# Six of eight experts' down projections with the weights standing and the tokens moving, and the result turned back

## Chip, core and metric

One core of a Trainium2 chip. The metric is the device time of one launch in microseconds (us), lower is better. Engines: TensorE (PE; its weight loads are PEld), VectorE (DVE), ScalarE (ACT), GpSimd (POOL), and SyncE (SP), which only issues transfers here.

## The reference, cut to what matters

The layer is a linear attention on 2048 tokens of 128 channels, and behind it a mixture of eight experts, each taking up to 307 tokens (`cap`). The change lies in the last five lines.

```python
probs = softmax(xf @ gate_w.T + gate_b)              # T = 2048 tokens, NE = 8 experts
topw, topi = top_k(probs, 2)
wm = where(routed, w_te, -1.0)
sel_w, sel_idx = top_k(wm.T, cap)                    # cap = int(1.2 * 2048 / 8) = 307
xg = xf[sel_idx]
h = gelu(einsum('ecd,edh->ech', xg, w1) + b1)        # 128 -> 512 channels
out = einsum('ech,ehd->ecd', h, w2) + b2             # 512 -> 128 channels
weighted = out * sel_w[..., None]
of = zeros((T, D)).at[sel_idx].add(weighted)
```

## The kernel before

It has three stages: the attention image by image (to about 46 us of the traced execution), the choice of tokens (to about 86 us), and the experts (to about 145 us), with a closing of sums and output behind them. The change is in the experts' stage. All is float32 there. Every engine runs its own list of instructions in order; between engines there are only counters (semaphores) that one raises and another waits for.

An expert `e` has 307 tokens, in three chunks of 128, 128 and 51 (`CHUNKS`, so `NC` is 3 and `LAST` is 2). The short chunks of two experts share one tile; the odd expert's lies in partitions 64 to 114. The steps for one expert:

- **gather** (GpSimd, L462 and L467): an indirect transfer for each full chunk from the DRAM array `table` to `xg`, whose storage is the tile `kv`. For an even expert a third one brings the short chunks of both experts of its pair. So an even expert has three gathers and an odd one two.
- **tokens_in** (TensorE, L1110): three transposes of `xg` into PSUM. VectorE copies the result to `xgT` (L857); for experts 0 and 1 ScalarE does (L575).
- **up** (TensorE, L1116): four products 128x307 (each is two instructions in the trace), then four Gelu evictions to `hid` by ScalarE (L589).
- **down** (TensorE, L1132): for each token chunk four products with the tokens as standing weights and `w2_sb` moving, 12 products or 24 instructions. Two PSUM banks take turns, so from the third chunk on each chunk waits for VectorE to have read the one two before it.
- **weigh_bias and tokens_out** (VectorE, L867 to L871 and L881): the bias times the routing weight goes to `wb2`, then one operation per chunk takes PSUM times the routing weight plus `wb2`, to `y` (storage: the tile `q_work`) or `y_tail`.
- **put** (GpSimd, L480 and L488): an indirect transfer for each full chunk of `y` to the DRAM array `parts`, and for each pair (and for experts 6 and 7 each by itself) one for the short chunks.

TensorE's list is: up(e), tokens_in(e+1), down(e). GpSimd's list is the loop at L505:

```python
for e in range(E):
    if e + 2 < E:
        pool.wait_ge(h_done, HC * (e + 1))
        gather_expert(e + 2)
    put(e)
```

So it is gather(2), put(0), gather(3), put(1) and so on to gather(7), put(5), put(6), put(7). When the last put has landed (`put_end`), SyncE loads the second half of the parts (L341), VectorE adds them and the output goes out.

Of the kernel before, what the change touches and what calls it, by code (L numbers as in the profile page):

```python
# [12 lines left out]
ALU = mybir.AluOpType  # L13
# [3 lines left out]
P = 128  # L17
# [9 lines left out]
def build(nc, x, w_qkv, q_gamma, q_beta, k_gamma, k_beta, gate_w, gate_b, w1, b1, w2, b2, out):  # L27
# [10 lines left out]

    LAST, HALF = NC - 1, P // 2
    assert CHUNKS[LAST][1] <= HALF and E % 2 == 0  # L40
    TE = NT * E
# [33 lines left out]
    with ExitStack() as ctx:  # L75
        def sb(name, shape, dt=F32):
            return ctx.enter_context(nc.sbuf_tensor(name, shape, dt))

        def sem(name):
            return ctx.enter_context(nc.semaphore(name))  # L80
# [6 lines left out]
        gate_bias = sb("gate_bias", [P, E])  # L87
        b1_rows = sb("b1_rows", [E * HC, P])
        b2_sb = sb("b2_sb", [P, E, C])
        w1_sb = sb("w1_sb", [C, E, HID])  # L90
# [65 lines left out]
        gateT = sb("gateT", [C, E])  # L156
        b1T = sb("b1T", [P, E * HC])
        logit = sb("logit", [P, NT, E])
# [48 lines left out]
        hid = sb("hid", [P, 2, HC, CAP])  # L207
        wb2 = sb("wb2", [P, 2, NC, C])
        y = q_work[:, :, :].rearrange("p a t -> p (a t)")[:, 0:E * LAST * C].rearrange(
            "p (e n c) -> p e n c", e=E, n=LAST)  # L210
# [12 lines left out]
        ps_x = banks[0]  # L223
        ps_ys = [banks[5], banks[7]]
        ps_grids = [banks[6], banks[4], banks[7]]
        ps_indexes = [banks[3], banks[5], banks[6]]
# [11 lines left out]
        cols_T, cols_ready, eps_ready = sem("cols_T"), sem("cols_ready"), sem("eps_ready")  # L238
        gate_T, b1T_done = sem("gate_T"), sem("b1T_done")
        var_ready, std_ready, rstd_ready = sem("var_ready"), sem("std_ready"), sem("rstd_ready")  # L240
# [14 lines left out]
        pair_gathered = [sem(f"pair_gathered{g}") for g in range(E // 2)]  # L255
        gathered = [sem(f"gathered{e}") for e in range(E)]
        xgT_done, xgT_ready, h_done, h_ready, y_done, y_ready = (
            sem("xgT_done"), sem("xgT_ready"), sem("h_done"), sem("h_ready"), sem("y_done"), sem("y_ready"))
# [26 lines left out]
        def tail_of(e):  # L285
            return (E // 2, 0) if e == E - 1 else (e // 2, e % 2 * HALF)

        def group_of(e):
            return next((e0, e1) for e0, e1 in GROUPS if e0 <= e < e1)
# [15 lines left out]
        def _(sp):  # L308
            for n, (b0, b1_) in enumerate(X_PARTS):
# [9 lines left out]
            sp.dma_start(b1_rows[:, :], b1.rearrange("e (c p) -> (e c) p", p=P)).then_inc(b_in, 16)  # L319
# [3 lines left out]
            sp.dma_start(b2_sb[:, :, :].rearrange("p e c -> p (e c)"),  # L323
                         b2.rearrange("e c -> (e c)").partition_broadcast(P)).then_inc(b_in, 16)
            sp.wait_ge(zeros_ready, 1)
# [22 lines left out]
        def _(pool):  # L348
# [123 lines left out]
            def put(e):  # L472

                done = put_last if e == E - 1 else put_early
                if e == 0:
                    pool.wait_ge(cleared, 64)
                for c in range(LAST):
                    at = e % 2 * LAST + c
                    pool.wait_ge(y_ready, NC * e + c + 1)
                    pool.indirect_dma_start(  # L480
                        out=parts, out_offset=bass.IndirectOffsetOnAxis(
                            ap=xg_rows[:, e // 2, at, C + E + e:C + E + e + 1], axis=0),
                        in_=y[:, e, c, :], in_offset=None).then_inc(done, 16)
                if e % 2 == 1 or e == E - 2:
                    tail, _ = tail_of(e)
                    n = HALF if e >= E - 2 else P
                    pool.wait_ge(y_ready, NC * (e + 1))
# [25 lines left out]
        def _(act):  # L513
# [68 lines left out]
            for e in range(E):  # L582
                if e == 1:
                    tokens_in(1)
                for c in range(HC):
                    act.wait_ge(h_done, HC * e + c + 1)
                    if e >= 2 and c == 0:
                        act.wait_ge(y_done, NC * (e - 1))
                    act.activation(hid[:, e % 2, c, :], ps_h[c][:, 0:CAP], ACT.Gelu,  # L589
                                   bias=b1T[:, e * HC + c:e * HC + c + 1]).then_inc(h_ready, 1)  # L590

        @block.vector
        def _(dve):
# [140 lines left out]
            def beside_counts(r):  # L734
# [21 lines left out]
                if r == 8:  # L756
                    dve.wait_ge(b1T_done, 1)
                    dve.tensor_copy(b1T[:, :], ps_T[:, 0:E * HC])

# [93 lines left out]
            def tokens_in(e):  # L853
# [3 lines left out]
                dve.tensor_copy(xgT[:, e % 2, :], ps_x[:, 0:CAP]).then_inc(xgT_ready, 1)  # L857

            def weigh_bias(e):
                at, last = e % 2 * HALF, CHUNKS[LAST][1]  # L860
                tail = slice(at, at + last)
                mine = slice(e % 2 * LAST, (e % 2 + 1) * LAST)
                dve.wait_ge(xgT_done, e + 1)
                if e >= 2:
                    dve.wait_ge(y_ready, NC * (e - 1))
                slot_of, to = tail_of(e)
                dve.tensor_copy(tail_rows[to:to + last, slot_of:slot_of + 1],  # L867
                                xg_rows[tail, e // 2, 2 * LAST, C + E + e:C + E + e + 1])
                dve.tensor_tensor(wb2[:, e % 2, 0:LAST, :], b2_sb[:, e, :].unsqueeze(1).broadcast_to([P, LAST, C]),
                                  xg[:, e // 2, mine, C + e:C + e + 1].broadcast_to([P, LAST, C]), ALU.mult)  # L870
                link(dve.tensor_scalar(wb2[tail, e % 2, LAST, :], b2_sb[tail, e, :], xg[tail, e // 2, 2 * LAST, C + e:C + e + 1],  # L871
                                       None, ALU.mult))

            def tokens_out(e):
                for c, (_, n) in enumerate(CHUNKS):
                    at = e % 2 * HALF if c == LAST else 0
                    own = slice(at, at + n)
                    dve.wait_ge(y_done, NC * e + c + 1)
                    slot_of, to = tail_of(e)
                    target = y[:, e, c, :] if c < LAST else y_tail[to:to + n, slot_of, :]  # L880
                    dve.scalar_tensor_tensor(target, ps_ys[(NC * e + c) % 2][own, 0:C],  # L881
                                             xg_chunk(e, c)[:, C + e:C + e + 1], wb2[own, e % 2, c, :],
                                             ALU.mult, ALU.add).then_inc(y_ready, 1)
# [14 lines left out]
            copy_index(2)  # L898
            dve.wait_ge(b_in, 32)
            weigh_bias(0)  # L900
            tokens_out(0)
            weigh_bias(1)
# [16 lines left out]
        def _(pe):  # L919
# [121 lines left out]

            pe.wait_ge(b_in, 32)
            pe.transpose(ps_T[:, 0:E * HC], b1_rows[:, :], ident[0:E * HC, 0:E * HC]).then_inc(b1T_done, 1)
            keep_warm(ps_kv, 20)
# [74 lines left out]
            def up(e):  # L1119
                pe.wait_ge(xgT_ready, e + 1)  # L1120
                for c in range(HC):
                    up_chunk(e, c)

            def down_chunk(e, k):
                if NC * e + k >= 2:
                    pe.wait_ge(y_ready, NC * e + k - 1)
                at, n = CHUNKS[k]
                y_at = e % 2 * HALF if k == LAST else 0
                for c in range(HC):
                    if k == 0:  # L1130
                        pe.wait_ge(h_ready, HC * e + c + 1)
                    ins = pe.matmul(ps_ys[(NC * e + k) % 2][y_at:y_at + n, 0:C], hid[:, e % 2, c, at:at + n],  # L1132
                                    w2_sb[:, e, c, :], start=(c == 0), stop=(c == HC - 1))
                ins.then_inc(y_done, 1)

            def down(e):
                for k in range(NC):
                    down_chunk(e, k)

# [40 lines left out]
```

## Time and profile before

| | |
|---|---|
| median of 3 runs | 160.53 us (159.89 to 160.65) |
| profiled execution | 159.06 us, of which the span of the trace is 157.3 us |
| busy over the span | PE 77%, DVE 54%, ACT 33%, POOL 46% |
| experts' stage, from gather(2) to the last put | 91.82 to 144.84 us |

The span is what the trace covers; 1.8 us of the profiled execution lie around it. In a row of the timeline the first number is the start in us, the second the duration, then come engine, line, operation, output and inputs, and how many like it were merged. What stands in brackets is the idle time of the engine ahead of the row, and what ended it.

### The profile page before, as it was taken

What the parts mean: (1) busy time and instruction counts of PE and PEld (TensorE: products, weight loads), DVE (VectorE), ACT (ScalarE), POOL (GpSimd) and SP (SyncE); (2) the same over time, 40 slices, a digit from 0 to 9 for tenths busy, and PEclk for the clock granted to TensorE, in tenths of its full rate; (3) what the DMA queues carried; (4) which work ended last, traced back from release to release, by engine and by line L of the source; (5) the groups of instructions that cost most, each with busy time, mean ns of one, the idle gap of its engine ahead of it and who ended that gap; (6) DMA issues with size and microseconds to landing.
All of it is one profiled execution on the core that took longest, in us unless ns stands there. A gap on an engine that the chain in (4) does not pass through costs nothing.

```text
span 157.3 us, 2498 instructions
## 1 busy us (share of the span) xinstructions
PE 121.4 (77%) x855; PEld 92.0 (59%) x855; DVE 85.0 (54%) x332; ACT 52.1 (33%) x141; POOL 71.6 (46%) x124
## 2 busy tenths in 40 slices
PE   6799999998786785779876899949695996994000
PEld 2377999997752443335665587838474885873000
DVE  1567789776769889877771114134113231534362
ACT  3399777661169900000000335031404050450000
POOL 7984365458350000003067047747764775456100
PEclk9999999999999779999975599999999699999555
DMA  4569999500000000072002001102220211115697
GB/s 116 141 173 401 308 298 396 242 0 4 0 0 0 6 0 0 0 223 81 19 19 54 25 19 54 54 33 54 55 55 29 52 53 45 33 46 167 179 273 224
DMA packets 15596, 15.46 MB, mean 98 GB/s; under 512 B 1816, under 2 KB 12224, under 8 KB 15584
## 3 DMA queue, kind: packets, MB, share of 16 engines
q1 hardware_dynamic: 14240, 12.45, 25.4%
q0 software_dynamic: 1344, 2.86, 6.6%
q8 instruction: 7, 0.11, 0.3%
q14 instruction: 5, 0.04, 0.1%
HBM read 9.67 MB, written 5.64 MB: 97 GB/s over the span
## 4 chain that ended last, share of the span: by engine, by line
PE 42%; issue 25%; ACT 11%; DMA 7%; another core or an unknown queue 5%; POOL 3%; DVE 3%; SPq 3%; POOLq 0%; DVEq 0%
PE bank L1132 13%; PE bank L1116 10%; PE bank L947 4%; ACT rows L570 4%; DMA xb<-parts 3%; ACT hid L589 2%; PE bank L974 2%; PE bank L987 2%; DMA vecs<-in_L_conv_k_beta_dram 2%; PE bank L977 2%; PE bank L942 2%; DMA parts<-y_tail,tail_rows 2%; PE bank L960 1%; PE bank L1004 1%
## 5 line engine op out<-in xcount | busy, mean ns | idle before, releaser
L1132 PE MATMUL bank<-w_sb,hid 128*128 128x128 f32 (+1 forms) x192 | 27.4, 296 | 4.9 <-ACT hid L589 3.7
L589 ACT ACTIVATE hid<-bank,b1T 128x307 f32<-128x307 f32 x32 | 15.7, 517 | 37.5 <-PE bank L1116 27.2
L1132 PEld LDWEIGHTS bank<-w_sb,hid 128*128 128x128 f32 (+1 forms) x192 | 23.7, 178 | 7.4 <-DVE y_tail L881 3.8
L462 POOL DMA_INDIRECT kv<-table,index x16 | 16.7, 1042 | 14.6 <-DVE index L851 5.4
L924 PE MATMUL bank<-warm_rhs 128*128 128x512 bf16 x76 | 21.3, 413 | 1.4 <-POOL warm_rhs L358 1.4
L1116 PE MATMUL bank<-xgT,w_sb 128*128 128x307 f32 x64 | 20.2, 461 | 0.6 <-ACT xgT L575 0.6
L480 POOL DMA_INDIRECT parts<-q_work,kv x16 | 16.0, 1000 | 9.3 <-DVE q_work L881 5.1
L881 DVE SCALAR_TENSOR_TENSOR q_work<-bank,kv,wb 128x128 f32<-128x128 f32 x16 | 5.6, 351 | 21.9 <-PE bank L1132 20.8
L1116 PEld LDWEIGHTS bank<-xgT,w_sb 128*128 128x128 f32 x64 | 12.4, 204 | 6.0 <-issue 2.9
L493 POOL DMA_INDIRECT w_h<-table,first_rows x1 | 1.2, 1190 | 27.4 <-DMA table<-rows 27.4
L1051 PEld LDWEIGHTS bank<-hits,ones 128*128 128x128 bf16 x160 | 6.1, 101 | 12.6 <-DVE hits L780 10.0
L1051 PE MATMUL bank<-hits,ones 128*128 128x56 bf16 x160 | 7.4, 197 | 7.2 <-DVE hits L780 7.2
L438 POOL TENSOR_TENSOR att<-att,xb 128x256 f32<-128x256 f32 x8 | 5.8, 726 | 12.9 <-DVE xb L665 12.9
L575 ACT ACTIVATE xgT<-bank 128x307 f32<-128x307 f32 x2 | 0.8, 424 | 32.4 <-issue 32.4
L924 PEld LDWEIGHTS bank<-warm_rhs 128*128 128x128 bf16 x76 | 6.8, 103 | 7.6 <-POOL warm_rhs L358 1.4
L947 PE MATMUL bank<-w_c,xT 128*128 128x256 f32 x32 | 8.4, 386 | 0.3 <-ACT kv L557 0.3
L881 DVE SCALAR_TENSOR_TENSOR y_tail<-bank,kv,wb 51x128 f32<-51x128 f32 x8 | 2.8, 350 | 10.0 <-remote 5.0
L488 POOL DMA_INDIRECT parts<-y_tail,tail_rows x5 | 5.4, 1078 | 4.8 <-DVE y_tail L881 4.2
L947 PEld LDWEIGHTS bank<-w_c,xT 128*128 128x128 f32 x32 | 5.9, 190 | 1.9 <-ACT kv L557 1.1
L1078 PE MATMUL bank<-oh_tok,oh_maj 128*64 128x24 f16 (+1 forms) x48 | 5.9, 279 | 1.2 <-DVE oh_maj L829 1.2
L1110 PE MATMUL bank<-ident,kv 128*128 128x128 f32 (+1 forms) x24 | 5.0, 286 | 2.5 <-DMA kv<-table,index 1.3
L857 DVE COPY xgT<-bank 128x307 f32<-128x307 f32 x6 | 2.9, 478 | 7.0 <-issue 7.0
(197 smaller groups left out, 237.6 us busy)
## 6 DMA issues: line engine op xcount, KB each, us to landing
w_sb<-in_L_ffn_w_dram SPq DMA_DIRECT2D x1, 2048.0 KB, 10.6
parts<-zeros SPq DMA_DIRECT2D x4, 512.0 KB, 7.8
table<-rows SPq DMA_DIRECT2D x1, 1152.0 KB, 5.9
x_sb<-parts SPq DMA_DIRECT2D x4, 256.0 KB, 3.0
xb<-parts SPq DMA_DIRECT2D x4, 256.0 KB, 4.3
out_dram<-att SPq DMA_DIRECT2D x4, 256.0 KB, 2.5
x_sb<-in_x_dram SPq DMA_DIRECT2D x1, 512.0 KB, 4.6
b_sb<-in_L_ffn_b_dram SPq DMA_DIRECT2D x1, 512.0 KB, 18.1
```

The costliest lines, as they stand in the source:

```text
L438: pool.tensor_tensor(x1[:, img(b), :], att[:, img(b), :], xb[:, img(b), :], ALU.add).then_inc(x1_ready, 1)
L462: pool.indirect_dma_start(out=xg_chunk(e, c), out_offset=None, in_=table, in_offset=bass.IndirectOffsetOnAxis(ap=index[:, index_at(e, c):i ...
L480: pool.indirect_dma_start(out=parts, out_offset=bass.IndirectOffsetOnAxis(ap=xg_rows[:, e // 2, at, C + E + e:C + E + e + 1], axis=0), in_ ...
L570: act.activation(rows[:, t, 0:C], x1[:, t, :], ACT.Identity, bias=shift2[:, t:t + 1], scale=rstd2[:, t:t + 1]).then_inc(x2_ready, 1)
L589: act.activation(hid[:, e % 2, c, :], ps_h[c][:, 0:CAP], ACT.Gelu, bias=b1T[:, e * HC + c:e * HC + c + 1]).then_inc(h_ready, 1)
L881: dve.scalar_tensor_tensor(target, ps_ys[(NC * e + c) % 2][own, 0:C], xg_chunk(e, c)[:, C + e:C + e + 1], wb2[own, e % 2, c, :], ALU.mult, ...
L924: pe.matmul(bank[:, 0:width], warm_rhs[:, 0:P], warm_rhs[:, 0:width], start=True, stop=True)
L947: ins = pe.matmul(ps_kv[:, i * 2 * C:(i + 1) * 2 * C], xT[:, t * P:(t + 1) * P], w_c[:, C:3 * C], start=True, stop=True)
L1051: ins = pe.matmul(ps_cnt[:, 0:CAND * E], ones16[:, :], hits[:, r % 2, :, t, :], start=(t == 0), stop=(t == NT - 1))
L1078: ins = pe.matmul(ps_grids[g][0:MAJ * m, 0:CM * m], majors[:, :, t], minors[:, :, t], start=(t == 0), stop=(t == NT - 1))
L1116: pe.matmul(ps_h[c][:, 0:CAP], w1_sb[:, e, c * P:(c + 1) * P], xgT[:, e % 2, :], start=True, stop=True).then_inc(h_done, 1)
L1132: ins = pe.matmul(ps_ys[(NC * e + k) % 2][y_at:y_at + n, 0:C], hid[:, e % 2, c, at:at + n], w2_sb[:, e, c, :], start=(c == 0), stop=(c == ...
```

## The change

For experts 0 to 5 (`TURNED = E - 2` is 6) the down projection keeps the weights `w2_sb` standing and moves all 307 tokens: four products 128x307 into one bank. The result lies channels by tokens, so ScalarE can add the bias while it copies the bank to `yT`; TensorE turns `yT` back with three transposes (`turn`; for odd experts the short chunk is a plain product with the identity, L1176 of the changed kernel), and VectorE multiplies by the routing weights, both full chunks in one operation. Experts 6 and 7 stay as they were. `turn(e-1)` stands in TensorE's list behind `tokens_in(e+1)`, one round later than the down projection that it finishes.

```diff
+            def down_turned(e):
+                if e >= 1:
+                    pe.wait_ge(yT_ready, e)
+                for c in range(HC):
+                    pe.wait_ge(h_ready, HC * e + c + 1)
+                    ins = pe.matmul(ps_yT[:, 0:CAP], w2_sb[:, e, c, :], hid[:, e % 2, c, :],
+                                    start=(c == 0), stop=(c == HC - 1))
+                ins.then_inc(yT_done, 1)
+            def turn(e):
+                pe.wait_ge(yT_ready, e + 1)
+                if e >= 1:
+                    pe.wait_ge(y_ready, 2 * e)
+                for k, (at, n) in enumerate(CHUNKS):
+                    y_at = e % 2 * HALF if k == LAST else 0
+                    block = ps_turned[y_at:y_at + n, k * C:(k + 1) * C]
+                    if y_at == 0:
+                        ins = pe.transpose(block, yT[:, e % 2, at:at + n], ident[:, :])
+                    else:
+                        ins = pe.matmul(block, yT[:, e % 2, at:at + n], ident[:, :], start=True, stop=True)
+                ins.then_inc(y_done, 1)
...
                 up(e)
                 if e + 1 < E:
                     tokens_in(e + 1)
+                if 1 <= e <= TURNED:
+                    turn(e - 1)
                 down(e)
...
+                if e < TURNED:
+                    act.wait_ge(yT_done, e + 1)
+                    if e >= 2:
+                        act.wait_ge(y_done, e - 1)
+                    act.activation(yT[:, e % 2, :], ps_yT[:, 0:CAP], ACT.Identity,
+                                   bias=bT[:, E * HC + e:E * HC + e + 1]).then_inc(yT_ready, 1)
...
+            def turned_out(e):
+                at, last = e % 2 * HALF, CHUNKS[LAST][1]
+                slot_of, to = tail_of(e)
+                dve.wait_ge(y_done, e + 1)
+                dve.tensor_tensor(y[:, e, :, :], ps_turned[:, 0:LAST * C].rearrange("p (n c) -> p n c", c=C),
+                                  main_weight(e), ALU.mult).then_inc(y_ready, 1)
+                dve.tensor_scalar(y_tail[to:to + last, slot_of, :], ps_turned[at:at + last, LAST * C:NC * C],
+                                  xg_chunk(e, LAST)[:, C + e:C + e + 1], None, ALU.mult).then_inc(y_ready, 1)
...
             for e in range(1, E):
+                tail_to(e)
+                if e >= TURNED:
+                    weigh_bias(e)
                 if e + 1 < E:
                     tokens_in(e + 1)
-                tokens_out(e)
-                if e + 1 < E:
-                    weigh_bias(e + 1)
+                if e - 1 < TURNED:
+                    turned_out(e - 1)
+                if e >= TURNED:
+                    tokens_out(e)
```

At the start one small transfer of `b2` joins those of SyncE, and the broadcast of `b2` shrinks from eight experts to two. GpSimd's list is what it was, instruction for instruction; only the counts of `y_ready` that its puts wait for are written in another way.

TensorE, from up(2) to the start of up(3), before:

```order
L1116 MATMUL bank<-xgT,w_sb 128x307 [waits h_ready] x3
L1110 MATMUL bank<-ident,kv 128x128 [waits xgT_ready,pair_gathered1,gathered3]
L1110 MATMUL bank<-ident,kv 128x128
L1110 MATMUL bank<-ident,kv 128x51
L1132 MATMUL bank<-w_sb,hid 128x128 [waits h_ready,y_ready]
L1132 MATMUL bank<-w_sb,hid 128x128 [waits h_ready] x3
L1132 MATMUL bank<-w_sb,hid 128x128 [waits y_ready]
L1132 MATMUL bank<-w_sb,hid 128x128 x3
L1132 MATMUL bank<-w_sb,hid 51x128 [waits y_ready]
L1132 MATMUL bank<-w_sb,hid 51x128 x3
L1116 MATMUL bank<-xgT,w_sb 128x307 [waits h_ready,xgT_ready]
```

The same place in the changed kernel, where L1143 is tokens_in(3), L1174 and L1176 are turn(1), and L1162 is down(2):

```order
L1149 MATMUL bank<-xgT,w_sb 128x307 [waits h_ready] x3
L1143 MATMUL bank<-ident,kv 128x128 [waits xgT_ready,pair_gathered1,gathered3]
L1143 MATMUL bank<-ident,kv 128x128
L1143 MATMUL bank<-ident,kv 128x51
L1174 MATMUL bank<-ident,yT 128x128 [waits y_ready,yT_ready]
L1174 MATMUL bank<-ident,yT 128x128
L1176 MATMUL bank<-ident,yT 51x128
L1162 MATMUL bank<-hid,w_sb 128x307 [waits h_ready,yT_ready]
L1162 MATMUL bank<-hid,w_sb 128x307 [waits h_ready] x3
L1149 MATMUL bank<-xgT,w_sb 128x307 [waits h_ready,xgT_ready]
```

What makes y(1) ready for VectorE was, before, down(1), one round earlier in the list; now it is turn(1), which stands behind tokens_in(3) and that one's wait for `gathered3`.

GpSimd in the changed kernel from gather(2) on, where L474 and L479 are gathers and L492 and L500 puts:

```order
L474 DMA kv<-table,index 128x144 [waits index_ready,h_done]
L474 DMA kv<-table,index 128x144 [waits index_ready]
L479 DMA kv<-table,index 128x144 [waits index_ready]
L492 DMA parts<-q_work,kv 21120x128 [waits y_ready,cleared]
L492 DMA parts<-q_work,kv 21120x128 [waits y_ready]
L474 DMA kv<-table,index 128x144 [waits index_ready,h_done]
L474 DMA kv<-table,index 128x144 [waits index_ready]
L492 DMA parts<-q_work,kv 21120x128 [waits y_ready] x2
L500 DMA parts<-y_tail,tail_rows 21120x128 [waits y_ready]
```

Nothing moved here: gather(2), put(0), gather(3), put(1), as before.

## Rows read from the trace of the kernel before

**Rows 1.** The page: busy time of each engine; the chain by line.
```profile
PE 121.4 (77%) x855; PEld 92.0 (59%) x855; DVE 85.0 (54%) x332; ACT 52.1 (33%) x141; POOL 71.6 (46%) x124
...
PE bank L1132 13%; PE bank L1116 10%; PE bank L947 4%; ACT rows L570 4%; DMA xb<-parts 3%; ACT hid L589 2%; PE bank L974 2%; PE bank L987 2%; DMA vecs<-in_L_conv_k_beta_dram 2%; PE bank L977 2%; PE bank L942 2%; DMA parts<-y_tail,tail_rows 2%; PE bank L960 1%; PE bank L1004 1%
```

**Rows 2.** Waits of GpSimd, 79 to 147 us: total, times, longest.
```profile
POOL parts L480 <- DVE q_work L881: 5.1, 4, 1.9
...
POOL parts L488 <- DVE y_tail L881: 4.2, 3, 1.9
```

**Rows 3.** Timeline of GpSimd in the experts' stage.
```profile
91.82 0.94 POOL L462 DMA_INDIRECT kv<-table,index  x1 [4.92 <-PE bank L1116]
...
94.31 0.95 POOL L467 DMA_INDIRECT kv<-table,index  x1 [0.30 <-issue]
...
105.30 1.08 POOL L488 DMA_INDIRECT parts<-y_tail,tail_rows  x1 [1.87 <-DVE y_tail L881]
106.68 0.99 POOL L462 DMA_INDIRECT kv<-table,index  x1 [0.30 <-issue]
...
109.23 0.94 POOL L467 DMA_INDIRECT kv<-table,index  x1 [0.30 <-issue]
...
113.08 0.99 POOL L462 DMA_INDIRECT kv<-table,index  x1 [0.30 <-issue]
...
144.84 1.21 POOL L488 DMA_INDIRECT parts<-y_tail,tail_rows  x1 [0.30 <-issue]
```

**Rows 4.** Windows view of GpSimd from gather(2) to the last put: busy us, instructions.
```profile
91.82:144.84 53.02, 34.63 (x36) 0.97 0.19 54
```

**Rows 5.** Timeline of TensorE in the experts' stage.
```profile
86.17 0.93 PE L1110 MATMUL bank<-ident,kv 128*128 128x128 f32 x3 [1.27 <-DMA kv<-table,index]
...
94.87 2.34 PE L1116 MATMUL bank<-xgT,w_sb 128*128 128x307 f32 x8
97.05 0.57 PE L1110 MATMUL bank<-ident,kv 128*128 128x128 f32 x3
...
100.54 2.33 PE L1116 MATMUL bank<-xgT,w_sb 128*128 128x307 f32 x8
...
108.81 2.34 PE L1116 MATMUL bank<-xgT,w_sb 128*128 128x307 f32 x8
112.36 0.60 PE L1110 MATMUL bank<-ident,kv 128*128 128x128 f32 x3 [1.21 <-issue]
112.90 3.06 PE L1132 MATMUL bank<-w_sb,hid 128*128 128x128 f32 x24
...
140.31 3.16 PE L1132 MATMUL bank<-w_sb,hid 128*128 128x128 f32 x24
```

**Rows 6.** Timeline of VectorE in the same stage.
```profile
101.81 0.35 DVE L881 SCALAR_TENSOR_TENSOR q_work<-bank,kv,wb 128x128 f32<-128x128 f32 x1 [2.53 <-PE bank L1132]
104.66 0.36 DVE L881 SCALAR_TENSOR_TENSOR y_tail<-bank,kv,wb 51x128 f32<-51x128 f32 x1 [2.50 <-remote]
...
113.06 0.48 DVE L857 COPY xgT<-bank 128x307 f32<-128x307 f32 x1 [2.83 <-issue]
```

**Rows 7.** Timeline of ScalarE in the same stage.
```profile
87.14 0.43 ACT L575 ACTIVATE xgT<-bank 128x307 f32<-128x307 f32 x1 [32.42 <-issue]
...
95.70 2.07 ACT L589 ACTIVATE hid<-bank,b1T 128x307 f32<-128x307 f32 x4 [3.28 <-issue]
104.70 1.74 ACT L589 ACTIVATE hid<-bank,b1T 128x307 f32<-128x307 f32 x4 [6.94 <-remote]
```

**Rows 8.** VectorE's PSUM product of 128x256 elements: ns min/median/max.
```profile
L662 DVE TENSOR_TENSOR att<-bank,kq_rstd x8: 424/425/425, 18.3 to 41.9; 128x256 f32<-128x256 f32 x8
```

**Rows 9.** Windows view: PE, PEld, DVE, ACT, POOL busy, granted clock, DMA, GB/s.
```profile
86.00:87.00 1.00, 0.83 (x3) 0.47 (x3) 0.00 (x0) 0.00 (x0) 0.90 (x1) 0.50 0.26 74
...
145.00:146.00 1.00, 0.00 (x0) 0.00 (x0) 0.94 (x2) 0.00 (x0) 1.00 (x1) 0.71 0.20 66
146.00:147.00 1.00, 0.00 (x0) 0.00 (x0) 0.03 (x1) 0.00 (x0) 0.05 (x1) 0.50 0.21 51
```

More of the change, by code:

```diff
@@ L39, in build @@
     LAST, HALF = NC - 1, P // 2
+    TURNED = E - 2
     assert CHUNKS[LAST][1] <= HALF and E % 2 == 0
@@ L87, in build @@
         gate_bias = sb("gate_bias", [P, E])
-        b1_rows = sb("b1_rows", [E * HC, P])
-        b2_sb = sb("b2_sb", [P, E, C])
+        b_rows = sb("b_rows", [E * HC + E, P])
+        b2_sb = sb("b2_sb", [P, E - TURNED, C])
         w1_sb = sb("w1_sb", [C, E, HID])
@@ L156, in build @@
         gateT = sb("gateT", [C, E])
-        b1T = sb("b1T", [P, E * HC])
+        bT = sb("bT", [P, E * HC + E])
         logit = sb("logit", [P, NT, E])
@@ L208, in build @@
         wb2 = sb("wb2", [P, 2, NC, C])
+        yT = sb("yT", [C, 2, CAP])
         y = q_work[:, :, :].rearrange("p a t -> p (a t)")[:, 0:E * LAST * C].rearrange(
@@ L224, in build @@
         ps_ys = [banks[5], banks[7]]
+        ps_yT = banks[5]
+        ps_turned = banks[6]
         ps_grids = [banks[6], banks[4], banks[7]]
@@ L286, in tail_of, with written @@
             return (E // 2, 0) if e == E - 1 else (e // 2, e % 2 * HALF)
+        def written(e, c):
+            if e < TURNED:
+                return 2 * e + (1 if c < LAST else 2)
+            return 2 * TURNED + NC * (e - TURNED) + c + 1
         def group_of(e):
@@ L587, in _ @@
                     if e >= 2 and c == 0:
-                        act.wait_ge(y_done, NC * (e - 1))
+                        act.wait_ge(yT_done, e - 1)
                     act.activation(hid[:, e % 2, c, :], ps_h[c][:, 0:CAP], ACT.Gelu,
-                                   bias=b1T[:, e * HC + c:e * HC + c + 1]).then_inc(h_ready, 1)
+                                   bias=bT[:, e * HC + c:e * HC + c + 1]).then_inc(h_ready, 1)
+                if e < TURNED:
+                    act.wait_ge(yT_done, e + 1)
[3 more added lines that the diff above has]
+                                   bias=bT[:, E * HC + e:E * HC + e + 1]).then_inc(yT_ready, 1)
         @block.vector
@@ L756, in beside_counts @@
                 if r == 8:
-                    dve.wait_ge(b1T_done, 1)
-                    dve.tensor_copy(b1T[:, :], ps_T[:, 0:E * HC])
+                    dve.wait_ge(bT_done, 1)
+                    dve.tensor_copy(bT[:, :], ps_T[:, 0:E * HC + E])
             for r, (half, shift) in enumerate(ROUNDS):
@@ L857, in tokens_in, with tail_to, main_weight @@
                 dve.tensor_copy(xgT[:, e % 2, :], ps_x[:, 0:CAP]).then_inc(xgT_ready, 1)
+            def tail_to(e):
+                at, last = e % 2 * HALF, CHUNKS[LAST][1]
+                slot_of, to = tail_of(e)
+                dve.wait_ge(xgT_done, e + 1)
+                dve.tensor_copy(tail_rows[to:to + last, slot_of:slot_of + 1],
+                                xg_rows[at:at + last, e // 2, 2 * LAST, C + E + e:C + E + e + 1])
+            def main_weight(e):
+                return xg[:, e // 2, e % 2 * LAST:(e % 2 + 1) * LAST, C + e:C + e + 1].broadcast_to([P, LAST, C])
             def weigh_bias(e):
@@ L861, in weigh_bias @@
                 tail = slice(at, at + last)
[L862 to L865, printed above, removed]
-                slot_of, to = tail_of(e)
[L867 to L872, printed above, removed]
+                dve.tensor_tensor(wb2[:, e % 2, 0:LAST, :], b2_sb[:, e - TURNED, :].unsqueeze(1).broadcast_to([P, LAST, C]),
+                                  main_weight(e), ALU.mult)
+                link(dve.tensor_scalar(wb2[tail, e % 2, LAST, :], b2_sb[tail, e - TURNED, :],
+                                       xg[tail, e // 2, 2 * LAST, C + e:C + e + 1], None, ALU.mult))
+            def turned_out(e):
+                at, last = e % 2 * HALF, CHUNKS[LAST][1]
+                slot_of, to = tail_of(e)
+                dve.wait_ge(y_done, e + 1)
[3 more added lines that the diff above has]
+                                  xg_chunk(e, LAST)[:, C + e:C + e + 1], None, ALU.mult).then_inc(y_ready, 1)
             def tokens_out(e):
@@ L877, in tokens_out @@
                     own = slice(at, at + n)
-                    dve.wait_ge(y_done, NC * e + c + 1)
+                    k = NC * (e - TURNED) + c
+                    dve.wait_ge(y_done, TURNED + k + 1)
                     slot_of, to = tail_of(e)
                     target = y[:, e, c, :] if c < LAST else y_tail[to:to + n, slot_of, :]
-                    dve.scalar_tensor_tensor(target, ps_ys[(NC * e + c) % 2][own, 0:C],
+                    dve.scalar_tensor_tensor(target, ps_ys[k % 2][own, 0:C],
                                              xg_chunk(e, c)[:, C + e:C + e + 1], wb2[own, e % 2, c, :],
@@ L1040, in _ @@
                     gate(s - 5)
-            pe.wait_ge(b_in, 32)
-            pe.transpose(ps_T[:, 0:E * HC], b1_rows[:, :], ident[0:E * HC, 0:E * HC]).then_inc(b1T_done, 1)
+            pe.wait_ge(b_in, 48)
+            pe.transpose(ps_T[:, 0:E * HC + E], b_rows[:, :], ident[0:E * HC + E, 0:E * HC + E]).then_inc(bT_done, 1)
             keep_warm(ps_kv, 20)
@@ L1122, in up @@
                     up_chunk(e, c)
-            def down_chunk(e, k):
-                if NC * e + k >= 2:
-                    pe.wait_ge(y_ready, NC * e + k - 1)
+            def down_turned(e):
[18 more added lines that the diff above has]
+                ins.then_inc(y_done, 1)
+            def down_chunk(e, k):
+                n_done = NC * (e - TURNED) + k
+                if n_done == 0:
+                    pe.wait_ge(yT_ready, TURNED)
+                elif n_done >= 2:
+                    pe.wait_ge(y_ready, 2 * TURNED + n_done - 1)
                 at, n = CHUNKS[k]
@@ L1136, in down @@
             def down(e):
-                for k in range(NC):
-                    down_chunk(e, k)
+                if e < TURNED:
+                    down_turned(e)
+                else:
+                    for k in range(NC):
+                        down_chunk(e, k)
             find_tokens(0, 0, NT // 2)
```

20 lines of the change are left out of this document (10 added, 10 removed).

## The prediction

> **What bounds the kernel now.** I read the page first, then the chain, then the waits and timelines of the experts' stage. The page shows TensorE busiest, at 77%, and the two projections L1132 and L1116 lead the chain [rows 1]. That invites a sum over TensorE alone. So the second view is the list of waits of the engine with the fewest instructions, GpSimd: its puts stand still for VectorE's results for 5.1 + 4.2 = 9.3 us in all [rows 2]. The third view is GpSimd's timeline. From the first gather of expert 2 to the last put it starts 36 transfers in 53.02 us [rows 3, 4]. Where it never waits, from 106.68 to 113.08, five steps take 6.40 us, so one transfer costs 1.28 us of this engine [rows 3]. The 35 steps between the 36 starts are then 44.8 us, and GpSimd stands still for only 53.0 - 44.8 = 8.2 us of the stage (the 9.3 us above hold some 0.3 us of ordinary issue each). So GpSimd is within 8.2 us of being the bound, and it is a strict list: what the change does to its waits counts almost one for one, since the closing (sums, output) starts from the last put at 144.84.
>
> The coupling goes both ways already. GpSimd's third gather for expert 4 starts at 109.23; TensorE has finished up(3) by about 111.15 and stands still until 112.36, when the transposes of expert 4's tokens begin [rows 3, 5]. From the start of a gather to the use of its tokens is thus 3.13 us.
>
> **What the change does on TensorE.** A down projection of 24 instructions takes 3.06 us [rows 5]; eight instructions with 307 moving columns take 2.34 us, as in up. It saves 0.7 us for each of six experts and adds the turning: three transposes, 0.54 us from the first to the next instruction behind them (112.36 to 112.90) [rows 5]; for odd experts the short one is a product in two instructions, 0.13 us more (3.06 / 24). Net per expert 0.7 - 0.6 = 0.1 us, 0.6 us in all. It also removes the waits for VectorE between chunks. Alone, this is nearly nothing.
>
> On VectorE an expert had three evictions of 0.35 us (L881) and the bias products; now it has one of 128x256 from PSUM, 0.42 us by its like in the attention [rows 8], and one of 51x128, at most 0.35 us. On ScalarE each of the six experts gets one more pass over 128x307, 0.42 us by the plain copy and 0.52 us by a Gelu (2.07 / 4) [rows 7]; between its Gelus there is room. The list shows no further table load. These two edits I cost at nothing, since neither engine is the late one; if they were exposed they would be some 0.1 us a round. The extra transfer of `b2` at the start and the smaller broadcast cost nothing either: `b2` is first needed long after.
>
> One small stall is new: ScalarE now copies expert 1's tokens behind its eviction of down(0). Down(0) starts at about 91.9 (up(1) follows it at 94.87, 3.0 us on) and will take 2.34 us, ScalarE then does 0.43 + 0.43 us, and up(1) starts near 95.4 instead of 94.87 [rows 5, 7].
>
> **What it does to the order, which is the large term.** Put(e) waits for y(e). Before, y(e) came out of down(e), and GpSimd could gather expert e+2 meanwhile. Now y(e) comes out of turn(e), and turn(e) stands in TensorE's list behind tokens_in(e+2), which waits for gather(e+2) to land. GpSimd's list says gather(e+2), put(e), gather(e+3). So a ring closes: gather(e+2) starts; it lands; TensorE takes the tokens in; turn(e); VectorE weighs; put(e) is issued; only then may gather(e+3) be issued. GpSimd now stands still from its last gather of a round until its first put.
>
> That wait, step by step:
> - from the start of the last gather to the start of tokens_in: 3.13 us (109.23 to 112.36) [rows 3, 5];
> - from there to turn: 0.54 us; from the start of three transposes to VectorE starting on them: 0.70 us (112.36 to 113.06) [rows 5, 6]; together 1.24 us;
> - VectorE's product 0.42 us [rows 8];
> - from its end to GpSimd's put: 0.28 us (104.66 + 0.36 to 105.30) [rows 3, 6];
> - less the 1.28 us that the gather step costs anyway.
>
> Even experts: 3.13 + 1.24 + 0.42 + 0.28 - 1.28 = 3.79 us; odd ones 0.13 more; mean 3.86. The ring runs for e = 0 to 5, so six times: 23.2 us. In the first of them tokens_in(2) can't start before up(1) is done, 95.4 + 2.2 = 97.6 against a landing at 94.31 + 3.13 = 97.4, 0.2 us more: 23.4 us. Behind that, put(5), put(6) and put(7) are eight or nine issues in a row; y(6) and y(7) come out of TensorE within about 8 us of turn(5), so I count no wait there. Waits of GpSimd go from 8.2 to 23.4 us: **+15.2 us**. A round is 5 x 1.28 + 3.86 = 10.3 us, against 7.0 us now (up(1) at 94.87, up(3) at 108.81, two rounds).
>
> **The clock.** In such a round TensorE has about 2.34 + 2.34 + 0.54 + 0.6 = 5.8 us of work and is idle for 4.5 us at a stretch. In the trace it goes idle at 143.47 (140.31 + 3.16), and the granted clock falls between 145 and 146 (0.71, then 0.50, that is from 2.4 to 1.2 GHz) [rows 5, 9]. A gap of 4.5 us is twice that, so I expect the tokens of rounds two to six to be taken in at 1.2 GHz. At 86 us the clock was 0.50 too, and the three transposes took 0.93 us against 0.57, and the copy behind them started 0.97 us after them against 0.70 [rows 5, 7, 9]. Scaling the 0.54 us to turn by 0.93 / 0.57 gives 0.88, and 0.88 + 0.97 - 1.24 = 0.6 us a round, **+3.0 us** for five. The projections at 1.2 GHz lie beside GpSimd's work and cost nothing as long as down and up together stay under the 8 us that the ring leaves them.
>
> **The landing, by trace and by rule.** The 3.13 us from issue to use are one row, and they count six times. The Trainium skill ("DMA: Bandwidth & Descriptors", Anatomy of one DMA, SWDGE path) gives about 2.0 us plus bytes over 436 GB/s for a DMA from GpSimd, so about 2.17 us for a gather of 74 KB, an estimate by that page. If it were counted from the start of the issue, each ring would be 0.96 us shorter, and the sum 5.8 us less, near 173 us. The trace's 3.13 us hold the 0.94 us of the issue itself, which is why I think the rule starts behind it.
>
> **Sum.** 15.2 + 3.0 = 18.2 us against the profiled execution of 159.06 us gives 177.3; the median of the runs is 160.53, 1.5 us above it, so 178.7, rounded to **179 us**. Bounds: with the clock held at full speed 175.7; with a landing 0.35 us shorter besides (the first gather was used 1.8 us after its record ended, here it is 2.2), 173.6. Upwards: see the late signals below.
>
> **Rivals.**
> - *The ring plus late signals* (chance 0.12). Where an odd expert's short chunk goes to partitions 64 up, something is slow now: down(1) starts at 97.6 (97.05 + 0.54), yet VectorE gets its second chunk at 101.81 and its third at 104.66, and ScalarE the first result of up(2) at 104.70, though TensorE's row has up(2) from 100.54 to 102.87 [rows 5 to 7]. An odd chunk is thus some 2.8 us behind the last. I have no cause for it. The changed kernel keeps a product to partitions 64 up in the turning of odd experts; if it is late by 2.8 us in three rings, 8.4 us come on top: 187 us.
> - *The other side: not slower* (chance 0.05). TensorE's waits between chunks and the late signals of experts 1, 3 and 5 vanish, and the ring costs little, since landing and turning hide behind issues. The floor is GpSimd's own 44.8 us: 8.2 us less than now, 152.3 us. It decides where the ring's wait per round falls under 8.2 / 6 = 1.4 us; my sum has 3.86, and the landing alone, 3.13 - 1.28 = 1.85, is above it. For it speaks only that TensorE leads the chain.
> - *Half a ring* (chance 0.03): a landing much faster in a quieter queue, 165 to 172 us.
> - The ring as summed, 173 to 183 us: chance 0.80.
>
> **Numbers.** The range goes from 173.5 (full clock, short landing) to 185 (one or two of the late signals). A measurement of this kernel tells about 0.5% from no change. Slower by over 0.5%: 0.95; within it 0.01; faster 0.04.
>
> **What would show it.** Right: GpSimd's waits in the stage near 23 to 26 us in total, each put(e, 0) for e up to 5 released by VectorE some 3 to 4 us after the last gather's end; rounds of 10 to 11 us; TensorE idle some 4 us ahead of each tokens_in, released by the gather; granted clock 0.5 in part of each round; down of six experts at 0.29 us per instruction at full clock. Wrong: rounds near 7 us, or puts released before the tokens of e+2 are in; then the order isn't what I read. If ScalarE's eviction or VectorE ends the waits instead, the mechanism is another one.

## The result, and the profile after

The changed kernel takes 175.34 us in the median (174.21 to 176.43, 4 runs), the kernel before 160.59 us (159.89 to 162.9, 4 runs). The ratio is 1.098 (95% interval 1.091 to 1.105). Some executions are disturbed and lie over 1.5% above the fastest of their kernel; the ratios below leave them out, the medians do not, and of the traces of kernels that gather further ahead only two are of undisturbed executions: the one with expert 7's short chunk at partition 0 and the changed one with gathers two experts further ahead. The two profiled executions lie at opposite ends of their runs, 159.06 and 176.43 us, so the traces differ by 17.4 us of span and the medians by 14.8.

The page of the changed kernel:

```profile
PE 127.0 (73%) x780; PEld 90.1 (52%) x780; DVE 78.9 (45%) x314; ACT 56.0 (32%) x147; POOL 71.2 (41%) x124
```

Every share fell against [rows 1], since the span grew: TensorE executes 75 instructions fewer and the kernel is slower. That all engines are idle for longer says that they wait, and not yet for what. GpSimd's waits in the experts' stage, to be read against [rows 2]:

```profile
POOL parts L492 <- DVE q_work L899: 11.9, 3, 4.5
POOL parts L492 <- DVE y_tail L901: 11.9, 3, 4.4
...
POOL parts L500 <- DVE y_tail L912: 1.9, 1, 1.9
```

23.8 us in six waits, one for each of the experts 0 to 5, and 1.9 us at the very end. The windows view of GpSimd from gather(2) to the last put, against [rows 4] (behind the bracket stand the granted clock, the share of the DMA engines and GB/s):

```profile
92.50:161.20 68.70, 34.25 (x35) 0.87 0.15 43
```

The stage has grown from 53.0 to 68.7 us, with the same transfers in it. Three timelines of the changed kernel, GpSimd, TensorE and VectorE, from gather(5) to put(3):

```profile
123.58 0.99 POOL L474 DMA_INDIRECT kv<-table,index  x1 [0.30 <-issue]
124.87 0.96 POOL L474 DMA_INDIRECT kv<-table,index  x1 [0.30 <-issue]
129.52 0.99 POOL L492 DMA_INDIRECT parts<-q_work,kv  x1 [3.68 <-DVE q_work L899]
```
```profile
123.33 2.23 PE L1149 MATMUL bank<-xgT,w_sb 128*128 128x307 f32 x8
127.42 0.64 PE L1143 MATMUL bank<-ident,kv 128*128 128x128 f32 x3 [1.87 <-DMA kv<-table,index]
127.99 0.44 PE L1174 MATMUL bank<-ident,yT 128*128 128x128 f32 x2
```
```profile
128.09 0.48 DVE L875 COPY xgT<-bank 128x307 f32<-128x307 f32 x1 [7.07 <-PE bank L1143]
128.81 0.42 DVE L899 TENSOR_TENSOR q_work<-bank,kv 128x256 f32<-128x256 f32 x1 [0.24 <-PE bank L1176]
```

This is one turn of the ring, read down the times: the last gather starts at 124.87, TensorE is released by the transfer at 127.42 (2.55 us), turn(3) starts at 127.99, VectorE weighs from 128.81 to 129.23, and GpSimd's put starts at 129.52. TensorE had been idle since 125.56.

### The profile page after: what moved, and what is told of

Same layout as the page of the kernel before. It is cut to its first block and busy times, and to the rows that moved or that the text cites. A ratio compares the mean times of both kernels' runs of the same rounds, so it can differ in the third digit from the quotient of the medians.

```text
span 174.7 us, 2339 instructions
## 1 busy us (share of the span) xinstructions
PE 127.0 (73%) x780; PEld 90.1 (52%) x780; DVE 78.9 (45%) x314; ACT 56.0 (32%) x147; POOL 71.2 (41%) x124
## 5 line engine op out<-in xcount | busy, mean ns | idle before, releaser
L492 POOL DMA_INDIRECT parts<-q_work,kv x16 | 16.0, 999 | 27.1 <-DVE q_work L899 11.9
L957 PE MATMUL bank<-warm_rhs 128*128 128x512 bf16 x76 | 23.0, 441 | 1.4 <-POOL warm_rhs L370 1.4
L474 POOL DMA_INDIRECT kv<-table,index x16 | 16.7, 1042 | 14.9 <-DVE index L869 5.4
L1162 PE MATMUL bank<-hid,w_sb 128*128 128x307 f32 x48 | 19.8, 575 | 0.0
L601 ACT ACTIVATE hid<-bank,bT 128x307 f32<-128x307 f32 x32 | 16.5, 517 | 9.9 <-PE bank L1149 9.8
L1143 PE MATMUL bank<-ident,kv 128*128 128x128 f32 (+1 forms) x24 | 5.6, 314 | 15.9 <-DMA kv<-table,index 8.4
L1149 PEld LDWEIGHTS bank<-xgT,w_sb 128*128 128x128 f32 x64 | 13.2, 211 | 7.3 <-issue 2.5
L1162 PEld LDWEIGHTS bank<-hid,w_sb 128*128 128x128 f32 x48 | 12.1, 265 | 5.3 <-issue 4.0
L607 ACT ACTIVATE yT<-bank,bT 128x307 f32<-128x307 f32 x6 | 3.1, 517 | 36.4 <-PE bank L1162 36.4
L1143 PEld LDWEIGHTS bank<-ident,kv 128*128 128x128 f32 (+1 forms) x24 | 3.2, 154 | 20.5 <-issue 11.5
L957 PEld LDWEIGHTS bank<-warm_rhs 128*128 128x128 bf16 x76 | 7.3, 109 | 9.3 <-issue 4.1
L1111 PEld LDWEIGHTS bank<-oh_tok,oh_maj 128*64 128x64 f16 (+1 forms) x48 | 5.5, 194 | 1.9 <-DVE oh_maj L847 1.9
```

Source lines behind the costliest of these rows:

```text
L474: pool.indirect_dma_start(out=xg_chunk(e, c), out_offset=None, in_=table, in_offset=bass.IndirectOffsetOnAxis(ap=index[:, index_at(e, c):i ...
L492: pool.indirect_dma_start(out=parts, out_offset=bass.IndirectOffsetOnAxis(ap=xg_rows[:, e // 2, at, C + E + e:C + E + e + 1], axis=0), in_ ...
L607: act.activation(yT[:, e % 2, :], ps_yT[:, 0:CAP], ACT.Identity, bias=bT[:, E * HC + e:E * HC + e + 1]).then_inc(yT_ready, 1)
L957: pe.matmul(bank[:, 0:width], warm_rhs[:, 0:P], warm_rhs[:, 0:width], start=True, stop=True)
L1111: ins = pe.matmul(ps_grids[g][0:MAJ * m, 0:CM * m], majors[:, :, t], minors[:, :, t], start=(t == 0), stop=(t == NT - 1))
L1143: ins = pe.transpose(ps_x[:, at:at + n], xg_chunk(e, c)[:, 0:C], ident[own, own])
```

## The experiments

**Opening the ring from the engines' side.** First TensorE's list alone:

```diff
-                if e + 1 < E:
-                    tokens_in(e + 1)
                 if 1 <= e <= TURNED:
                     turn(e - 1)
+                if e + 1 < E:
+                    tokens_in(e + 1)
                 down(e)
```

> The changed kernel with turn(e-1) ahead of tokens_in(e+1) in TensorE's list, VectorE's list as it is. Theory (ring: put(e) waits for the gather of e+2 through the lists): the ring stays closed, since VectorE weighs y(e-1) behind its copy of the tokens of e+1; only the 0.2 to 0.9 us that turning took behind the transposes go in four of six rounds. 174 us, GpSimd's waits in the stage 21 to 22 us instead of 23.8. Rival 1 (TensorE's order alone closes the ring): near 162 us. Rival 2 (the turned form itself is slow, an eviction and a turning more per expert, order does not matter): as the changed kernel, 175 us, and the next kernel too.

173.85 us (171.66 to 174.17), 1.078 of the kernel before (1.067 to 1.089). GpSimd still waits 12.4 + 10.7 = 23.1 us for VectorE in six waits, more than the 21 to 22 expected, though the time is as forecast. So moving turn(e-1) on TensorE is not enough: VectorE's list has the copy of the tokens of e+1 ahead of the weighing of e-1, and a ring goes through any list that orders the two.

Then VectorE's list as well:

```diff
+                if e - 1 < TURNED:
+                    turned_out(e - 1)
                 if e + 1 < E:
                     tokens_in(e + 1)
-                if e - 1 < TURNED:
-                    turned_out(e - 1)
```

> Both lists swapped: turn(e-1) ahead of tokens_in(e+1) on TensorE, and weighing of e-1 ahead of the copy of the tokens of e+1 on VectorE. Theory: the ring opens, put(e) needs only up(e+1) and turn(e); GpSimd's waits fall from 23.8 to about 9 us; 161 to 164 us. Rival 1: as the kernel with TensorE's list alone swapped. Rival 2: 175 us.

165.88 us (164.99 to 166.25), 1.033 (1.028 to 1.038); 8 us less than with TensorE alone, and 2 to 5 us more than I expected. GpSimd's waits are 15.4 us, not 9. So the swap opens the ring, but not fully. Put(1) and put(4) are no longer waited for at all. What remains are y(0), which comes late since up(1) must run first (3.8 us), y(2), which VectorE weighs at 112.98 though TensorE's row has turn(2) at 110.01 (2.5 us), y(3) (2.3 us), and 5.2 us ahead of put(5), after TensorE waited 4.3 us for the tokens of expert 6. The last one shows what the swap leaves: down(5) still stands behind tokens_in(6), so put(5) needs the gather of expert 6, which GpSimd issues one round earlier; down(5) then took 4.45 us, at the low clock, and not 2.34.

**Opening it from GpSimd's side**, everything else as in the change:

```diff
             gather_expert(1)
+            gather_expert(2)
             for e in range(E):
-                if e + 2 < E:
+                if e + 3 < E:
                     pool.wait_ge(h_done, HC * (e + 1))
-                    gather_expert(e + 2)
+                    gather_expert(e + 3)
                 put(e)
```

> The changed kernel with GpSimd gathering one expert further ahead (gather(e+3), then put(e)); TensorE's and VectorE's lists as in the change. Theory: tokens of e+2 have landed long before tokens_in(e+2), the ring is opened from the other side; the last put starts near 140 us instead of 161, and the time is 155 to 158 us, below the kernel before. Rival 2 (the turned form itself is slow): 170 us or more.

161.21 us (157.91 to 162.85) beside 162.78 us for the kernel before on the same chip, 0.994 (0.983 to 1.005). One line of GpSimd's list takes back the whole loss. It is not the 155 to 158 us that I expected. What is missing shows in VectorE's timeline of this kernel (`remote` is how the trace names a releaser that it finds on no engine of this core):

```profile
121.72 0.48 DVE L876 COPY xgT<-bank 128x307 f32<-128x307 f32 x1 [9.31 <-remote]
```

The copy of expert 5's tokens starts at 121.72, while TensorE's row has their transposes at 114.38 to 115.01. These are the late signals of the prediction, at the last expert (2.5 us each before its second and third chunk) and now also in the middle of the stage, where no product goes near partition 64 but one of the turning. The changed kernel with both lists swapped and gathers two experts further ahead, the last one below, has the same at this place. Its TensorE and ScalarE at down(3):

```profile
108.96 2.34 PE L1164 MATMUL bank<-hid,w_sb 128*128 128x307 f32 x8
```
```profile
118.02 0.52 ACT L609 ACTIVATE yT<-bank,bT 128x307 f32<-128x307 f32 x1 [8.74 <-remote]
```

ScalarE takes the bank 6.7 us after the products' row has ended (111.30). Every kernel below with gathers further ahead has such gaps.

**Closing the ring in the kernel before**, without anything of the turned form:

```diff
                     gather_expert(e + 2)
+                    pool.wait_ge(xgT_done, e + 3)
                 put(e)
```

> The kernel before with one wait more: GpSimd's put(e) also waits until TensorE has transposed the tokens of e+2, so the ring of the change stands in the kernel before without its turned form. Theory (the ring is the price): per round the measured 2.6 us from the last gather to tokens_in, 0.7 us to its signal, less the 1.3 us of the issue, some 2.1 us, plus 1.9 us once at the end, 14 to 15 us of waits against 8.2: 166 to 169 us. Rival 2 (the turned form is the price): 160 to 161 us.

168.65 us (168.44 to 169.27), 1.052 (1.043 to 1.061). GpSimd's waits in this kernel:

```profile
POOL parts L480 <- PE bank L1111: 16.2, 6, 3.1
...
POOL parts L488 <- DVE y_tail L882: 1.9, 1, 1.9
POOL parts L480 <- DVE q_work L882: 1.6, 4, 0.7
```

One added wait on GpSimd, on a signal that TensorE gives anyway, costs 8.0 us. With the two openings above, this is the ring shown from both sides. The changed kernel takes 6.7 us more than this one, and its ring also holds the turning and the weighing: from the start of tokens_in to the put it is 0.90 us in this kernel (five rounds, 0.88 to 0.92) and 2.24 us in the changed one (1.85 to 2.92), which makes 6.7 us in five rounds.

**The clock's share.** Twelve idle products behind up(2) to up(5) of the changed kernel:

```diff
                 up(e)
+                if 2 <= e < TURNED:
+                    keep_warm(banks[7], 12)
                 if e + 1 < E:
                     tokens_in(e + 1)
```

> The changed kernel with twelve idle products (bf16, 128x512, into a bank nobody reads) behind up(2) to up(5), filling 2.6 us of TensorE's wait for the gather. The prediction had 0.6 us for the low clock in each of five rounds: 172.5 us. From the trace of the changed kernel, where only the rounds of experts 1 and 2 take tokens in at a low clock: 1 us less, 174 us. If the filling delays tokens_in instead: above 175.

175.88 us (175.02 to 176.43), 1.094 (1.087 to 1.102): no gain, and not the 174 us that I expected. The filling didn't delay the tokens either: tokens_in starts 2.5 to 2.7 us after the last gather's start, as without it. In the changed kernel, the granted clock (the number behind the five engines, as in [rows 9]) around the tokens of expert 3 (106.8 us) and of expert 6 (138.6 us):

```profile
106.00:108.00 2.00, 1.19 (x5) 0.76 (x5) 0.19 (x1) 0.00 (x0) 0.00 (x0) 0.50 0.05 14
...
138.00:140.00 2.00, 1.43 (x8) 1.07 (x9) 0.76 (x2) 0.00 (x0) 0.00 (x0) 0.89 0.04 8
140.00:142.00 2.00, 2.00 (x6) 1.30 (x5) 0.98 (x5) 0.00 (x0) 1.27 (x2) 0.50 0.00 0
```

and in the one with the filling, at the same two places:

```profile
106.00:108.00 2.00, 1.47 (x8) 0.90 (x9) 0.55 (x2) 0.00 (x0) 0.00 (x0) 1.00 0.00 0
...
136.00:138.00 2.00, 0.96 (x4) 0.57 (x5) 0.00 (x0) 0.00 (x0) 0.00 (x0) 0.70 0.13 37
138.00:140.00 2.00, 2.00 (x6) 1.60 (x7) 1.64 (x6) 0.00 (x0) 0.45 (x1) 0.50 0.00 0
```

Of the five rounds in which TensorE waits for tokens, the filling saved 0.8 us in the first (2.92 to 2.10 us from tokens_in to the put) and 0.4 in the second, and lost 0.7 in the fourth (1.85 to 2.51) and 0.3 in the fifth (2.09 to 2.43), where the low clock now fell on the transposes: 0.2 us in all. The fifth has no filling of its own. In the changed kernel the clock falls mostly after the tokens are in, in the down projection, where nothing of the ring waits for it.

**Where the late signals come from.** First the place in PSUM: an odd expert's short chunk as 115 tokens to partitions 0 to 114 in place of 51 to partitions 64 to 114.

```diff
-                y_at = e % 2 * HALF if k == LAST else 0
+                y_at = 0
+                if e % 2 and k == LAST:
+                    at, n = at - HALF, n + HALF
```

> The kernel before, where the short chunk of an odd expert's down projection takes 115 standing tokens (192 to 306) and writes PSUM partitions 0 to 114, in place of 51 tokens to partitions 64 to 114; the rows that are read lie where they lay. Same number of instructions. Theory (the position at partition 64 makes signals late): the late signals of experts 1, 3 and 5 (2.8 us each for two chunks) are gone, GpSimd's waits fall by 4 to 6 us, 155 to 157 us. Rival (they come from something else, such as transfers or fetching): 160.5, and the same gaps of 2.5 us at the odd experts' second and third chunk.

160.12 us (159.69 to 160.77), 0.999 (0.995 to 1.003), and the late signals stay, moved by a chunk. VectorE in this kernel, chunks of expert 1:

```profile
100.24 0.35 DVE L881 SCALAR_TENSOR_TENSOR q_work<-bank,kv,wb 128x128 f32<-128x128 f32 x1 [2.29 <-PE bank L1134]
103.12 0.35 DVE L881 SCALAR_TENSOR_TENSOR q_work<-bank,kv,wb 128x128 f32<-128x128 f32 x1 [2.54 <-PE bank L1134]
103.51 0.36 DVE L881 SCALAR_TENSOR_TENSOR y_tail<-bank,kv,wb 51x128 f32<-51x128 f32 x1
```

Now the first and the second chunk are late, and the short one follows at once. The position is not the cause, and the forecast of 155 to 157 us with it is refuted.

Then GpSimd's traffic: the puts of the full chunks of experts 0 to 6 left out, 14 of 21, so those rows are missing from the output. SyncE, which waits for the early puts, counts fewer.

```diff
-        EARLY_PUTS = LAST * (E - 1) + E // 2
+        EARLY_PUTS = E // 2
...
-                for c in range(LAST):
+                for c in range(LAST if e == E - 1 else 0):
```

> The kernel before without the puts of the full chunks of experts 0 to 6 (14 of the 21 indirect transfers to parts; those rows of the output are left out). Question: what makes TensorE's signals late. If GpSimd's transfers collide with them, the gaps of 2.5 us before VectorE's L881 go, and the last put starts near 137 us: 152 us. If they come from TensorE running without a break, they stay or get more: 156 us or more.

150.94 us (150.75 to 151.38), 0.942 (0.934 to 0.950). Every late signal is gone. VectorE in this kernel:

```profile
98.83 0.35 DVE L881 SCALAR_TENSOR_TENSOR q_work<-bank,kv,wb 128x128 f32<-128x128 f32 x1 [0.56 <-PE bank L1132]
99.72 0.35 DVE L881 SCALAR_TENSOR_TENSOR q_work<-bank,kv,wb 128x128 f32<-128x128 f32 x1 [0.54 <-PE bank L1132]
100.73 0.36 DVE L881 SCALAR_TENSOR_TENSOR y_tail<-bank,kv,wb 51x128 f32<-51x128 f32 x1 [0.66 <-issue]
```

The three chunks of expert 1 come at 0.9 and 1.0 us from each other, and so do those of all other experts; before, they came 2.9 us apart [rows 6]. TensorE runs from 91 to 134 us without a break here, so an unbroken TensorE alone does not make its signals late. This ties the late signals to the puts. But the edit takes away three things at once, the transfers, GpSimd's work of issuing them and its waits for VectorE; which of them matters, and how it delays a signal, is not shown by these runs. Nor is it shown how much of the 9.7 us between this kernel and the one before is lateness and how much is 14 issues fewer.

**What is left when GpSimd gathers further ahead.** The kernel before with gathers one expert further ahead (the diff of the opening above):

> The kernel before with GpSimd gathering one expert further ahead. If its waits for gathers are what the 8.2 us of GpSimd's waiting come from: 156 to 158 us. If the late signals of odd experts set its pace: no gain over 1 us, 159 to 161, since they come from TensorE's short chunk of odd experts, not from the gathers.

159.16 us (157.34 to 160.7), 0.987 (0.974 to 1.000). The low end of its interval is a gain of 4 us, the high end none; late signals are still there (VectorE's gaps before 107.87, 110.75, 122.22, 125.08 and 127.95 are 2.3 to 2.5 us each). They now fall on experts 2 and 4, so they don't belong to odd experts either. That gathering further ahead gives this kernel at most some 4 us, and the changed one 14, says that it is the ring that it opens there.

The changed kernel with both lists swapped and gathers one further:

> The changed kernel with both lists swapped and gathers one expert further ahead. Theory: with the ring opened by the gathers already, the swap adds up to 0.6 us a round in which y is ready earlier, but GpSimd is nearly always busy by then: within 1 us of the kernel with further gathers alone. If the swap and the gathers open different waits: 2 us or more below it.

161.46 us (157.33 to 162.52). The record has no ratio for it; its median is within 1 us of that of the kernel with the gathers alone, as expected, but the two weren't measured side by side. And the same with the last expert's short chunk at partition 0:

> As the kernel with both lists swapped and further gathers, and besides the short chunk of expert 7 from 115 standing tokens to partitions 0 to 114. If the position at partition 64 makes the last expert's second and third chunk late (2.5 us each before VectorE), the last put starts up to 1.6 us or more sooner: 1 to 2 us less. Rival: the same time.

161.42 us (160.32 to 163.05), 1.006 (1.001 to 1.011). Expert 7's second chunk still comes 2.8 us after its first, and only the short one follows at once; again it is not the position.

Two experts further ahead, in the kernel before and in the changed one with both lists swapped, on one chip:

> The kernel before with gathers two experts further ahead (four experts gathered before the first put). GpSimd then has no wait for landing left; TensorE should run without a break: 47 us of work from 88 us on, last put near 140, 155 us. If late signals of TensorE set the pace, no better than with one expert further ahead: 158 to 160 us.

159.88 us (158.69 to 164.03), 0.994 (0.989 to 0.999), as the second of the two theories has it, and not 155.

> The changed kernel with both lists swapped and gathers two experts further ahead, to be compared with the same in the kernel before. If the turned form is worth its 0.1 us of TensorE per expert and no more: the same time within 1%. If it frees something (fewer waits between TensorE and VectorE): 2 us or more below. If its extra hops cost: 1 to 3 us above. I take the last, 160 us.

159.89 us (158.0 to 162.52), 0.993 (0.987 to 0.999). The time is the forecast one, but the theory behind it, that the extra hops cost 1 to 3 us, is not borne out: with the ring out of the way, the turned form and the plain one are equal within 0.1%. In both, an idle time of ScalarE of 9 us and one or two of VectorE, 5 to 8 us in all, are ended by a late signal. I take these to be why both stop near 160 us; no run here takes the lateness away and keeps all puts. None of the versions that compute everything is clearly faster than the kernel before: these two by 0.6 and 0.7%, the kernel before with gathers one further by 1.3% with an interval that reaches 1.000.

## Why the prediction was right, point by point

- **The mechanism.** GpSimd's put(e) waits for the gather of e+2 through TensorE's list: shown by opening the ring on either side and by closing it in the kernel before. The list of VectorE closes the same ring a second time, which the prediction did not say; it counted VectorE as passed through, not as a second lock. Of the signs that it named, each put(e, 0) up to e = 5 was released by VectorE, 3.5 to 4.6 us after the last gather's end. The rounds took 9.8 us in the mean, 8.5 to 9.4 behind an even expert's put and 10.9 to 11.3 behind an odd one's, where 10 to 11 was said, and TensorE was idle ahead of tokens_in for 3.6 to 3.8 us in three rounds but only 1.6 and 1.9 in the two others.
- **Six waits of 3.86 us, 23.2 us.** Measured 23.8 us in six waits, of which 0.3 us each are ordinary issue: 22.0 us, with the clock in them. The prediction had 23.4 without the clock and 26.4 with it, so the ring was forecast 4.4 us too dear. Its terms:
  - *From gather to tokens 3.13 us*: mis-sized. It is 2.55 to 2.63 us in all five rounds where TensorE waited for it. The row that I took, [rows 3, 5], was a round with a wait of TensorE that the trace puts down to nothing, half a microsecond longer. Such rounds occur (in the kernel before with the ring closed one of five takes 3.15 us, 120.03 to 123.18, and the others about 2.6), but they are not the rule. One row was used six times; it cost about 5 x 0.55 = 2.7 us. The rule of the Trainium skill ("DMA: Bandwidth & Descriptors", Anatomy of one DMA) gave an estimate of 2.17 us. The measured 2.6 from the start of the issue, or 1.6 from its end, lies on neither reading of it.
  - *Turning and weighing 1.94 and 2.07 us at full clock*: 1.85 for an even and 2.09 and 2.10 for odd experts. Right.
  - *The first round* needed up(1): tokens_in(2) at 98.00, 3.01 us after the gather's start against 3.3 forecast. ScalarE's pass with bias takes 0.52 us, the upper bound named, not the 0.43 that this term used.
- **The clock, +3.0 us.** Measured some 1.2 us: only the round at 106.8 us took its tokens in at the low clock (2.92 us against 2.10), that at 118.7 half (2.26 against 1.85). As expected, the granted clock fell to 0.50 in four of the five rounds, but mostly behind the transposes: at 127.42 and 138.57 the tokens were taken in at full speed, and the down projection behind them was the slow one (3.91 and 3.92 us). The filling moved this cost and did not remove it.
- **The late signals.** Held as a rival with 8.4 us in three rings, tied to partition 64. There is none in the ring. They are in expert 7's down, where the last put waits 1.9 us for y_tail, which the sum did not have. The tie to the position was wrong by both tests.
- **The saving on TensorE.** A turned down takes 2.34 us at full clock against 3.06, as forecast, and the form is worth nothing once the ring is open.
- **The sum.** Stage 68.7 - 53.0 = 15.7 us; the start of the stage 0.7 us later; and the closing 1.0 us longer, since the last put lands 3.64 us after its start in place of 2.48. Together 17.4 us in the traces, where the prediction had 18.2. That these two lie so close is luck in part: the landing (2.7) and the clock (1.8) were 4.5 us too high, and the last put's wait, the start of the stage and the closing, which the sum had at nothing, are 1.6 + 0.7 + 1.0 = 3.3 us. The median moved by 14.8 us, so the forecast of 179 us was 3.7 us high; 2.6 us of that is the difference between the two profiled executions and the medians.
- **Rivals that fell.** "Not slower": the ring's wait per round would have had to be under 1.4 us and is 3.7. "Half a ring": the landing was faster by 0.55 us, where 172 us would have needed about 1.2 us (7 us in six rings).

## What to carry to other kernels

When a step is moved one round later in an engine's list, ask whose data the steps that it is moved past wait for, and whether the engine that loads those data waits in its own list for the moved step. If so, a ring closes that no busy time shows; all engines grow idle together. Here it was opened most cheaply where the transfers are issued, one round further ahead; who opens it by reordering the steps has to do so in every list that orders the two. A duration that goes six times into a sum is worth two rows.

## What the runs showed that I had not expected

TensorE's signals can reach VectorE and ScalarE late while its rows show the work done: 2.9 us apart (98.93, 101.81 and 104.66 in the kernel before), or 6.7 us after the last product's row. The ends of products in these rows are modelled by the profiler, so the record doesn't tell a late signal from a late product. In the four kernels with the ring there are none until the last expert. But that TensorE rests in every round there is not enough of a reason: with both lists swapped it rests too, and y(2) is 2.5 us late. With 14 of 21 puts left out there are none at all, at 91 to 134 us of unbroken products. They are not tied to PSUM partition 64. Nor do they follow the transfers of instructions: the kernel before has one in each of 88 to 91, 113 to 116, 120 to 125 and 134 to 138 us, and late signals at 99 to 105, 114 to 120 and 130 to 134, and the kernel without the puts has such transfers (105 to 110, 113 to 116, 129 to 134) and no late signal. How the puts and TensorE's signals hang together stays open.
